# A three-attention block pipelined over 64 images: other places in the engines' queues, and two transfers issued by GpSimd

## The edit

Six things are moved or reshaped:

- GpSimd, at the start of a slot, issues the two transfers `o_sum<-att`, in place of SyncE.
- SyncE pads q and k ahead of storing the row maximum. The scratch tensor is (32, P) in place of (P, 32), and the maximum is fetched by one transfer in place of four.
- VectorE divides ahead of `finish` (the gate and residual behind fc2) in place of behind it.
- The raw context is transposed one slot before the image enters, ahead of the transposed scores, into Y1 in place of Y2; ScalarE copies it out behind the copies of q and k, and `crT` has 5 buffers in place of 4.
- In two slots of three, V is projected ahead of the transposed scores in place of behind them.
- `attend` waits for the context copy, and Y2 no longer does.

```diff
             def store_max(slot, n, l):
-                sp.dma_start(max_dram[slot % 2], nmT[slot % 2][:, :]).then_inc(m_stored[l], 16)
+                sp.dma_start(max_dram[slot % 2].rearrange("j (k i) -> k j i", k=4), nmT[slot % 2][:, :]).then_inc(m_stored[l], 16)
             def pad_max(slot, n, l):
-                for c in range(C4):
-                    sp.dma_start(qp[l][HD:P:32, c, :].bitcast(F32).rearrange("p (k i) -> p k i", k=4),
-                                 max_dram[slot % 2].rearrange("(k c g) i -> c g k i", k=4, g=G)[c]).then_inc(m_padded[l], 16)
+                sp.dma_start(qp[l][HD:P:32, :, :].bitcast(F32),
+                             max_dram[slot % 2].rearrange("(c g) q -> g c q", g=G)[:, 0:C4]).then_inc(m_padded[l], 16)
...
# SyncE's loop
-                if task_n(slot):
-                    move_attention(slot - 1, *task_n(slot))
...
-                if task_c(slot):
-                    store_max(slot, *task_c(slot))
                 if task_b(slot):
                     pad_q(slot, *task_b(slot))
                     pad_k(slot, *task_b(slot))
                 if task_c(slot):
+                    store_max(slot, *task_c(slot))
                     pad_max(slot, *task_c(slot))
...
# GpSimd
+            def move_attention(slot, n, l):
+                src, dst = att[slot % 2], o_sum[slot % 2]
+                pool.wait_ge(att_copied[l], n + 1)
+                nc.gpsimd.dma_start(dst[0:P:2, 1, :], src[1:P:2, 0, :]).then_inc(o_moved[l], 16)
+                nc.gpsimd.dma_start(dst[1:P:2, 0, :], src[0:P:2, 1, :]).then_inc(o_moved[l], 16)
...
             for slot in range(SLOTS):
+                if task_n(slot):
+                    move_attention(slot - 1, *task_n(slot))
                 if task_i(slot) is not None:
                     input_base(task_i(slot))
                 if task_a(slot):
                     norm_step(slot, *task_a(slot))
...
# ScalarE
+            def context_copy(n):
                 act.wait_ge(tc_done, n + 1)
-                after(act, v_done[2], n - 3)
-                nc.scalar.copy(flat(crT[n % 4][:, :, :]), Y2[:, D:2 * D]).then_inc(tc_copied, 1)
+                after(act, v_done[2], n - 4)
+                nc.scalar.copy(flat(crT[n % 5][:, :, :]), Y1[:, 0:D]).then_inc(tc_copied, 1)
...
                 if task_b(slot):
                     kq_copy(slot, *task_b(slot))
+                if task_i(slot + 1) is not None:
+                    context_copy(task_i(slot + 1))
                 if task_d(slot):
                     exps(slot, *task_d(slot))
...
# VectorE's loop
+                if task_n(slot):
+                    divide(slot, *task_n(slot))
                 if task_fc2(slot) is not None:
                     finish(task_fc2(slot))
-                if task_n(slot):
-                    divide(slot, *task_n(slot))
...
# TensorE
             def transpose_context(slot, n):
-                after_task(pe, v_copied, last(task_b, slot))
-                y2_free(slot)
+                pe.wait_ge(xc_loaded[n % 2], 32 * (n // 2 + 1))
+                after_task(pe, att_copied, last(task_d, slot - 1))
...
             def attend(slot, n, l):
                 pe.wait_ge(v_copied[l], n + 1)
                 after_task(pe, att_copied, last(task_d, slot - 1))
+                if last(task_i, slot + 1) is not None:
+                    pe.wait_ge(tc_copied, last(task_i, slot + 1) + 1)
...
                 if task_a(slot):
                     project_out(slot, *task_a(slot))
+                if task_i(slot + 1) is not None:
+                    transpose_context(slot, task_i(slot + 1))
+                if task_b(slot) and slot % STEP != 0:
+                    project_v(slot, *task_b(slot))
                 if task_d(slot):
                     scores_transposed(slot, *task_d(slot))
                 if task_i(slot) is not None:
                     transpose_inputs(slot, task_i(slot))
-                if task_b(slot):
+                if task_b(slot) and slot % STEP == 0:
                     project_v(slot, *task_b(slot))
...
-                if task_i(slot) is not None:
-                    transpose_context(slot, task_i(slot))
```

More of the change, by code:

```diff
@@ L155, in build @@
         c_in = ring(2, "c_in", [P, D])
-        crT = ring(4, "crT", [P, KT, P])
+        crT = ring(5, "crT", [P, KT, P])
         xb = ring(6, "xb", [P, D])
@@ L263, in build @@
         m_padded = sems("m_padded", 3)
-        max_dram = [nc.dram_tensor(f"max_scratch{j}", (P, 32), F32, kind="Internal").ap() for j in range(2)]
+        max_dram = [nc.dram_tensor(f"max_scratch{j}", (32, P), F32, kind="Internal").ap() for j in range(2)]
         gates_dram = nc.dram_tensor("gates_scratch", (B, 4 * D), F32, kind="Internal").ap()
@@ L344, in store_max @@
                 if before:
-                    sp.wait_ge(m_padded[before[1]], 64 * (before[0] + 1))
-                sp.dma_start(max_dram[slot % 2], nmT[slot % 2][:, :]).then_inc(m_stored[l], 16)
+                    sp.wait_ge(m_padded[before[1]], 16 * (before[0] + 1))
+                sp.dma_start(max_dram[slot % 2].rearrange("j (k i) -> k j i", k=4), nmT[slot % 2][:, :]).then_inc(m_stored[l], 16)
             def pad_max(slot, n, l):
@@ L519, in gelu @@
                 last_op.then_inc((gelu_a_done, gelu_done)[half], 1)
+            context_copy(0)
             for slot in range(SLOTS):
@@ L712, in y2_free @@
                         return pe.wait_ge(gelu_done, task_fc1(s) + 1)
-                    if task_i(s) is not None:
-                        return pe.wait_ge(tc_copied, task_i(s) + 1)
                     if task_b(s):
@@ L737, in project_kq @@
                 y0_free(slot)
-                for c0, w, tile in ((0, w_q[l], src), (D, w_k[l], (cT, src, crT[n % 4])[l])):
+                for c0, w, tile in ((0, w_q[l], src), (D, w_k[l], (cT, src, crT[n % 5])[l])):
                     for m in range(KT):
@@ L746, in project_v @@
                 y2_free(slot)
-                src = (cT, xT[(slot - 1) % 2], crT[n % 4])[l]
+                src = (cT, xT[(slot - 1) % 2], crT[n % 5])[l]
                 for t in range(KT):
@@ L761, in scores_transposed @@
                 pe.wait_ge(k_ones[l], 16 * (n + 1))
-                pe.wait_ge(m_padded[l], 64 * (n + 1))
+                pe.wait_ge(m_padded[l], 16 * (n + 1))
                 after_task(pe, max_done, last(task_c, slot))
@@ L782, in transpose_context @@
             def transpose_context(slot, n):
-                after_task(pe, v_copied, last(task_b, slot))
-                y2_free(slot)
+                pe.wait_ge(xc_loaded[n % 2], 32 * (n // 2 + 1))
+                after_task(pe, att_copied, last(task_d, slot - 1))
                 for t in range(KT):
-                    last_op = nc.tensor.transpose(Y2[:, D + t * P:D + (t + 1) * P], c_in[n % 2][:, t * P:(t + 1) * P], ident)
+                    last_op = nc.tensor.transpose(Y1[:, t * P:(t + 1) * P], c_in[n % 2][:, t * P:(t + 1) * P], ident)
                 last_op.then_inc(tc_done, 1)
@@ L831, in fc2 @@
                     last_op.then_inc(fc2_done, 1)
+            transpose_context(-1, 0)
             for slot in range(SLOTS):
```

## The computation

```python
def _attend(q, k, v):                                   # 16 heads, HD = 16
    attn = jnp.einsum('bhnd,bhsd->bhns', q, k) * SCALE
    attn = jax.nn.softmax(attn, axis=-1)
    return jnp.einsum('bhns,bhsd->bhnd', attn, v)       # heads joined again
# layer 0: adaptive norm of x and of the context, q from x, k and v from the context
x = x_q + (attention @ Wp + bp)
# layer 1
xm = _ln(x) * (1.0 + sc_sa) + sh_sa                     # q, k, v from xm
x = x + g_sa * (_attend(q, k, v) @ sa_proj_w + sa_proj_b)
# layer 2: q from _ln(x), k and v from the raw context
x = x + (_attend(q, k, v) @ ca_proj_w + ca_proj_b)
xm = _ln(x) * (1.0 + sc_ff) + sh_ff
x = x + g_ff * (jax.nn.gelu(xm @ fc1_w + fc1_b) @ fc2_w + fc2_b)
```

## Baseline

| | before |
| --- | --- |
| median of 3 runs, us | 2145.78 (2140.76 to 2150.6) |
| profiled execution, us | 2134.09 |
| its span, us | 2132.3 |
| granted TensorE clock, mean | 0.969 |
| TensorE matmul busy | 1892.9 us, 89% |
| VectorE busy | 1462.7 us, 69% |
| ScalarE busy | 1295.2 us, 61% |
| GpSimd busy | 350.3 us, 16% |
| chain of waits: TensorE, VectorE, issue, DMA | 70%, 16%, 6%, 4% |

### One profiled run, no edit

How to read it: one execution, slowest core, us unless ns; L and a number is a source line. 1 busy time by engine, 2 the same in 40 slices (tenths; PEclk the granted TensorE clock), 3 DMA queues, 4 the chain that set the end, 5 groups by cost and what they waited for, 6 DMA issues and landing times.

```text
span 2132.3 us, 61851 instructions
## 1 busy us (share of the span) xinstructions
PE 1892.9 (89%) x23882; PEld 1620.3 (76%) x23882; DVE 1462.7 (69%) x2584; ACT 1295.2 (61%) x2751; POOL 350.3 (16%) x589
## 2 busy tenths in 40 slices
PE   4479998999999999999999999999999899999976
PEld 4467887787778878877877887787777778778765
DVE  1367777777777777677777777777776767777642
ACT  0246666666666666666666666666666666666632
POOL 0111211111111111111111111111111111111100
PEclk8789999999999999999999999999999999999978
DMA  5233333333333333333333333333333333333210
GB/s 192 74 90 98 98 91 98 93 88 100 102 94 88 100 100 98 88 99 93 88 98 101 97 88 98 93 90 98 101 96 86 100 89 90 98 97 91 74 36 23
DMA packets 315010, 198.08 MB, mean 93 GB/s; under 512 B 66784, under 2 KB 304544, under 8 KB 314592
## 3 DMA queue, kind: packets, MB, share of 16 engines
q1 hardware_dynamic: 314720, 194.12, 32.0%
HBM read 61.10 MB, written 11.80 MB: 34 GB/s over the span
## 4 chain that ended last, share of the span: by engine, by line
PE 70%; DVE 16%; issue 6%; DMA 4%; SPq 2%; ACT 1%; POOL 0%; DVEq 0%; ACTq 0%; POOLq 0%
PE ps_y L741 13%; PE ps_y L819 11%; PE ps_y L829 10%; PE ps_x L768 9%; PE ps_y L749 8%; DVE nm L590 7%; PE ps_y L756 5%; DVE rsum L582 5%; PE ps_y L803 5%; PE ps_x L726 4%; DMA qp<-q 4%; PE ps_y L792 1%; DVE tmp_y L645 1%; PE ps_y L778 1%; PE ps_y L786 1%
## 5 line engine op out<-in xcount | busy, mean ns | idle before, releaser
L590 DVE TENSOR_REDUCE nm<-ps_x 128x16 f32<-128x2048 f32 x192 | 439.7, 2290 | 133.7 <-PE ps_x L726 133.7
L499 ACT ACTIVATE prob<-ps_x 128x1024 f32<-128x1024 f32 x384 | 372.3, 1022 | 222.0 <-PE ps_x L768 221.3
L582 DVE RECIPROCAL rsum<-o_sum 128x256 f32<-128x256 f32 x192 | 334.6, 1743 | 0.0
L427 POOL TENSOR_TENSOR rstd<-ve,eps_pow 128x1 f32<-128x1 f32 x192 | 104.3, 543 | 1322.2 <-DVE ve L621 1322.2
L491 ACT ACTIVATE q<-ps_y,cols 128x128 f32<-128x128 f32 x384 | 120.0, 364 | 323.8 <-PE ps_y L741 323.8
L768 PEld LDWEIGHTS ps_x<-qp,kp 17*128 17x128 f32 x6144 | 195.9, 191 | 142.6 <-issue 142.3
L768 PE MATMUL ps_x<-qp,kp 17*128 17x128 f32 x6144 | 231.2, 288 | 75.4 <-DVE nm L590 65.8
L819 PE MATMUL ps_y<-mlpT,w_fc 128*128 128x128 f32 x2048 | 258.8, 281 | 0.9 <-ACT mlpT L454 0.9
L819 PEld LDWEIGHTS ps_y<-mlpT,w_fc 128*128 128x128 f32 x2048 | 252.2, 198 | 5.2 <-ACT mlpT L454 1.3
L829 PE MATMUL ps_y<-w_fc,hT 128*128 128x256 f32 x1024 | 241.7, 379 | 1.9 <-ACT hT L517 1.5
L741 PE MATMUL ps_y<-xT,w_q 128*128 128x128 f32 x1536 | 228.9, 293 | 2.6 <-ACT cT L454 1.7
(11 more groups left out here) (76 smaller groups left out, 2686.9 us busy)
## 6 DMA issues: line engine op xcount, KB each, us to landing
gate<-gates_scratch SPq DMA_DIRECT2D x64, 512.0 KB, 3.7
qp<-q SPq DMA_DIRECT2D x192, 128.0 KB, 2.8
kp<-k SPq DMA_DIRECT2D x192, 128.0 KB, 2.4
o_sum<-att SPq DMA_DIRECT2D x384, 64.0 KB, 1.9
qp<-q SPq DMA_DIRECT2D x192, 112.0 KB, 3.2
kp<-k SPq DMA_DIRECT2D x192, 112.0 KB, 2.4
qp<-max_scratch SPq DMA_DIRECT2D x768, 2.0 KB
x_in<-in_x SPq DMA_DIRECT2D x64, 128.0 KB, 2.1
```

The costliest lines, as they stand in the source:

```text
L499: nc.scalar.activation(prob[:, :, 2 * t:2 * t + 2, :], x_of[:, :, 2 * t:2 * t + 2, :], ACT.Exp, scale=SCALE).then_inc(done[l], 1)
L582: nc.vector.reciprocal(flat(rsum[:, :, :]), o_and_sum[:, 1, :]).then_inc(sum_inverted[l], 1)
L590: nc.vector.tensor_reduce(nm[slot % 2][:, 0:H].rearrange("p (c g) -> p g c", g=G), x_of, AX.X, ALU.max, negate=True).then_inc(max_done[l], 1)
```

## Measured

The kernel now needs 5.4% less time.

| | before | after |
| --- | --- | --- |
| median, us | 2147.22 (2140.76 to 2150.6, 4 runs) | 2029.28 (2024.2 to 2037.27, 4 runs) |
| ratio of the times | | 0.9458, 95% interval 0.9418 to 0.9497 |
| span of the profiled execution, us | 2132.3 | 2028.9 |
| TensorE matmul busy, share of the span | 1892.9 us, 89% | 1885.1 us, 93% |
| GpSimd busy | 350.3 us | 570.2 us |

A forecast was written before the change was run, and what follows sets the result against it. The prediction took TensorE, running its queue in order, as the bound. Its terms, 1.05 + 0.85 + 0.1 - 0.25 = 1.75 us an image, times 64 = 112 us, gave 2146 - 112 = 2034 us, range 1996 to 2098 us.

The forecast's parts named there:

- the wait behind the row maximum: TensorE's transposed scores wait for the row maximum; with the divide earlier, all 1.05 us an image should go.
- the 0.95 us that the scores wait for padding: TensorE's scores wait for late padded q and k; SyncE's lighter queue should remove 0.85 of 0.95 us an image.
- the 0.30 us behind the V copy: TensorE's context transpose waits for the V copy; 0.1 of 0.3 us an image should go, since attention needs that copy.
- 0.25 us given back by copies, exponentials and GpSimd's issuing: Copies of the maximum, exponentials and GpSimd's issuing may cost 0.25 us an image, subtracted from the gain.
- room for two issues: GpSimd's 4.97 us idle before its reciprocal root holds its two issues if each takes under 2 us.
- the rival: GpSimd's issues delay its root 1 us in each of three slots: 2226 us; slower by over 0.5% had chance 0.09.

## Afterwards

### Why the prediction was right in its sum and wrong in its terms

The main cause, outright: the kernel is bound by TensorE, which waited 2.30 us an image in the one short slot where an image enters, and the change takes 1.43 us of that away and 0.34 us of matmul time besides. The largest part is SyncE's queue. Before, the store of the row maximum stood ahead of the padding of q and k and waited for VectorE, so the padding went out 1.69 us behind the copy of q (median); now it goes out 0.03 us behind it. With padding of q and k ahead of the store of the row maximum, one fetch in place of four and the moves on GpSimd, and nothing else, the kernel took 2057.21 us of 2142.38 on that chip, 1.23 of 1.78 us an image. The context transpose and the place of V's projection bring 0.17 us more. The divide ahead of `finish` brings 0.38 us (2048.22 us with it undone). The forecast was 2034 us, the result 2029.28.

- Forecast: the wait behind the row maximum, 1.05 us an image, goes entirely. It did: no such wait is left, though the maximum starts 1.3 us sooner behind its scores (0.72 in place of 2.02 us) and not the 2 us forecast. But its worth is not its length. With the divide put back, the transposed scores again wait 1.05 us, and the kernel loses only about 20 us, 0.38 us an image, because the wait for the padding shrinks from 0.85 to 0.14 us.
- Forecast: of the 0.95 us that the scores wait for padding, 0.85 go. This is the step that failed. Only 0.10 went in the whole change. SyncE's and GpSimd's part alone removed it (1.4 us in 47 images). The divide's new place brought it back (0.14 us without, 0.85 with it): it shortens the slot by about 1 us, while the chain from copied q over four issues of about 0.65 us and the last landing (2.4 us in the median) cannot shrink with it. I added two waits of one slot as if each ended by itself; they lie on two paths that run side by side.
- Forecast: of the 0.30 us behind the V copy, 0.1 go. All of it went; no wait behind the V copy is left in the steady stretch after.
- Forecast: 0.25 us given back by copies, exponentials and GpSimd's issuing. Nothing of that is seen: TensorE has no such wait in the steady stretch.
- Not in the sum at all: matmuls take 0.34 us an image less, 22 us in all. About 0.2 us go with the granted clock, which rose from 0.99 to 1.00 as the pauses shrank; 0.15 us are there in images at full clock too (28.51 to 28.36 us), with a cause that stays open. The 0.34 us made up for half of the missing 0.75 us. The 0.20 us on V and the 0.25 us not given back made up for the rest. That the total came out is luck: three misses the other way happened to cancel the one on the padding.
- Forecast: GpSimd has room for two issues if each takes under 2 us. They do: in the short slot they take 0.59 and 0.54 us and leave it 1.54 us idle before the reciprocal root, so the rival, a root delayed by 1 us in each slot, never came about.

What I did not see, in the prediction nor in my first theory of the experiments, is what GpSimd's two issues are for. With them back on SyncE the kernel took 2248.67 us, slower than before the change. The padding goes out only 0.26 us later; but the 512 KB gate load, which stands behind the moves, then goes out 0.47 us ahead of it in place of 2.25 us. The longest padding of q then lands after 5.9 us (4.4 with the change as made), the scores wait 2.5 us an image, and the clock falls behind the pauses (0.93 in the steady stretch), which costs another 1.9 us an image (30.29 against 28.41 us of matmuls). With the moves on SyncE and the gate load put behind the padding, the kernel took 2026.28 us, the time of after. So the 220 us between these kernels are one transfer's place in one queue, and not GpSimd's help as such. The Trainium skill, DMA: Bandwidth & Descriptors, section "Issuing engines are not separate DMA queues", says that transfers run on the same DMA engines whoever starts them, and that spreading the issues saves only the issuer's time. The run with the moves on SyncE and the load behind agrees: the issuer's time that GpSimd saves is worth nothing here (ratio 0.9448 with SyncE issuing, 0.9458 with GpSimd).

The same collision probably explains why the divide ahead of `finish` alone makes the kernel before slower (2210.0 us): the row maximum and its store come earlier, and the distance from gate load to padding falls from 1.87 to 0.94 us. This is argued from the timeline, the late transfers (the longest padding of q lands after 5.6 us, in the kernel before after 4.3) and the run that moved the load in the other kernel; the divide alone with the load moved away was not run. In the kernel before, at 1.87 us, the load does no harm: with the load alone moved it took 2140.37 us, 0.9988 of its time (0.9963 to 1.0014).

### What to carry to other kernels

Two waits in the same slot are often two paths side by side: what the removal of one is worth is the distance to the next path, not the length of the wait, and only a run with that one part undone tells it. When an issue is moved from one queue to another, look at what stands behind it there: a large transfer that slips to just ahead of small, urgent ones cost far more here (220 us) than the issues it made room for. Put the large transfer behind the urgent ones by order, not by luck of the timing, and count what a pause does to TensorE's clock besides the pause.

### What the runs showed of the hardware

- A pause of 1.89 us in front of the scores was followed by q and k projections of 3.71 us in place of 1.98, and an image at a granted clock of 0.90 took 3.2 us more matmul time; in the two kernels that came out slower than before (the divide moved alone, and the change with the moves on SyncE) the slowed matmuls cost 1.5 and 1.9 us an image. A pause of 1.85 us in the same kernel, ending at 1025.37 us, was followed by projections at full speed (1.98 us), so nearly the same pause does not always lower the clock. The kernels whose longest wait of TensorE was 1.1 us (SyncE's and GpSimd's part alone; the change with the divide put back) kept a granted clock of 1.00 in the steady stretch. The Trainium skill, TensorE: Matmul & The Clock Gate, section "What's actually happening", says that the throttled state is the default and that activity releases it; the traces agree in that in the steady stretches the clock was low only during or behind pauses.
- A padding transfer of 112 KB, which lands in 2.4 us in the median after the change, landed after 4.19 us in an image where 512 KB had been issued 0.47 us ahead of the paddings on the same queue. With 2.25 us between them the medians are 2.3 and 2.4 us and the longest of q is 4.4 us. With the load behind the paddings they are 2.3 and 2.4 us and 4.1 us, so at 2.25 us the load shows no clear effect.
- GpSimd needs 0.54 to 0.59 us to issue a transfer of 64 KB between partitions, about the same as SyncE (medians of 0.54 and 0.60 us). They landed in 2.3 us after the change and in 1.8 us with the divide still behind `finish`, against 1.9 us from SyncE (medians).
